# Side steps of attention and of a feed-forward chain put at other places in a fused sandwich kernel

### What is the reference?

```python
x = x + ln(attention(ln(x)))   # causal, 16 heads of 16, 4 key heads, rotary, bf16
x = x + ln(ffn(ln(x)))         # silu(x W1^T) * (x W3^T), Hadamard over 1024, W2
x = x + ln(ln(x) @ (Wr + Wc) + bias)   # 256 x 256 decay matrices
x = x + ln(experts(ln(x)))     # 8 experts, all computed, weighted by the router
# attention
p = softmax(where(causal, q @ k.T * D ** -0.5, min))
out = (p @ v) @ Wo
# router
inh = sigmoid(x @ Wr / temperature)
distance = abs(inh - 1 / e)
weights = exp(-distance / 0.1) * in_zone      # else the best two by exp(-distance / 0.3)
weights = weights / max(sum(weights), 1e-8)
# experts
h = silu(x @ Wg[e]) * (x @ Wu[e])
out = sum(weights[e] * (h @ Wd[e]))
```

### Which lines change?

In attention, the projections of block 2 go from stage 3 to stage 4 and those of block 3 to later turns of stage 7; rotations, layernorm tiles and weight preparation move with them. The output projection of block 0 goes from stage 4 to stage 5, and `norm` one turn earlier. In stage 15 the layernorm of the FFN's first input starts one turn later, and its transposes (`x1T`, 0) go from turn 11 to turn 16. In the FFN, the rules of `ffn_plan` are replaced by a table, `HALVES`, that names the half unit of each step of each chain: half 2n comes after `gu` n, half 2n+1 after `down` n-2. A layernorm there has three steps instead of two: statistics (`ls`), the root on GpSimd (`rs`, which was part of `ls`), and the application (`lf`).

```diff
--- before.py
+++ after.py
@@ -23,6 +23,7 @@
 
 
 
+import collections
 from contextlib import ExitStack
 
 import concourse.bass as bass
@@ -132,27 +133,27 @@
     return groups
 
 
-QKV_AT = {0: (1, 1, (2, 3, 4, 5)), 3: (2, 0, (1, 2, 4, 4)), 7: (3, 4, (5, 6, 7, 8))}
+QKV_AT = {0: (1, 1, (2, 3, 4, 5)), 4: (2, 1, (5, 7, 8, 9)), 7: (3, 6, (7, 8, 9, 10))}
 BESIDE = {
     0: [(1 + t + ROPE_AFTER, ("rope", 1, t)) for t in range(TB)],
     1: [(1, ("ln_stats", ("in", 2))), (2, ("ln_apply", ("in", 2))), (3, ("ln_tile", 2, 0)), (4, ("ln_tile", 2, 1))],
     2: [(2, ("ln_tile", 2, 2)), (3, ("ln_tile", 2, 3)), (3, ("ln_stats", ("in", 3)))],
-    3: [(4, ("ln_apply", ("in", 3))), (4, ("rope", 2, 0))],
-    4: [(1, ("rope", 2, 1)), (4, ("zero", 2)), (9, ("rope", 2, 2))],
-    5: [(1, ("rope", 2, 3)), (9, ("ln_tile", 3, 0)), (11, ("ln_tile", 3, 1))],
-    6: [(1, ("ln_tile", 3, 2)), (3, ("ln_tile", 3, 3)), (9, ("prep13", 0))],
-    7: [(1, ("prep13", 1)), (9, ("rope", 3, 0))],
-    8: [(1, ("zero", 3)), (3, ("rope", 3, 1)), (9, ("rope", 3, 2))],
-    9: [(2, ("rope", 3, 3)), (9, ("prep13", 2))],
+    3: [(4, ("ln_apply", ("in", 3)))],
+    4: [(4, ("zero", 2)), (9, ("rope", 2, 0)), (11, ("rope", 2, 1))],
+    5: [(1, ("rope", 2, 2)), (9, ("rope", 2, 3))],
+    6: [(1, ("ln_tile", 3, 0)), (2, ("ln_tile", 3, 1)), (9, ("ln_tile", 3, 2)), (10, ("ln_tile", 3, 3))],
+    7: [(1, ("prep13", 0)), (11, ("zero", 3))],
+    8: [(1, ("rope", 3, 0)), (4, ("rope", 3, 1)), (8, ("rope", 3, 2)), (17, ("rope", 3, 3))],
+    9: [(2, ("prep13", 1)), (9, ("prep13", 2))],
     10: [(2, ("prep13", 3)), (17, ("hadamard", 0))],
     11: [(10, ("w2T", 0, 0)), (12, ("w2lo", 0, 0)), (13, ("w2T", 0, 1)), (15, ("w2lo", 0, 1))],
     12: [(1, ("hadamard", 1)), (14, ("decay", 0))],
     13: [(1, ("decay", 1)), (5, ("w2T", 1, 0)), (7, ("w2lo", 1, 0)), (9, ("w2T", 1, 1)), (11, ("w2lo", 1, 1)),
          (14, ("decay", 2))],
     14: [(1, ("ln_stats", ("post", 0))), (3, ("ln_apply", ("post", 0))), (3, ("x1", 0)), (16, ("decay", 3))],
-    15: [(7, ("ln_stats", ("ffn", 0))), (8, ("ln_stats", ("post", 1))), (9, ("ln_apply", ("ffn", 0))),
-         (10, ("ln_apply", ("post", 1))), (10, ("x1", 1)), (11, ("x1T", 0)), (12, ("ln_stats", ("post", 2))),
-         (14, ("ln_apply", ("post", 2))), (14, ("x1", 2))],
+    15: [(8, ("ln_stats", ("ffn", 0))), (10, ("ln_apply", ("ffn", 0))), (11, ("ln_stats", ("post", 1))),
+         (13, ("ln_apply", ("post", 1))), (13, ("x1", 1)), (14, ("ln_stats", ("post", 2))),
+         (16, ("ln_apply", ("post", 2))), (16, ("x1", 2)), (16, ("x1T", 0))],
 }
 
 
@@ -200,13 +201,13 @@
 
         if s:
             at(3, ("oT", s - 1))
-            at(4, ("norm", s - 1))
+            at(3, ("norm", s - 1))
         if s + 2 < NS:
             at(max(n // 2 - 1, 1), ("qT", s + 2))
-        if g == 0 and s:
-            at(6, ("aT", qb - 1))
-            at(7, ("y", qb - 1, 0))
-            at(9, ("y", qb - 1, 1))
+        if s in (G + 1, 2 * G, 3 * G):
+            at(6, ("aT", s // G - 1))
+            at(7, ("y", s // G - 1, 0))
+            at(9, ("y", s // G - 1, 1))
         if g == 2 and qb + 1 < NB:
             at(KEYS if qb else 0, ("kT", qb + 1, 0))
             at(KEYS + 2 if qb else 1, ("kT", qb + 1, 1))
@@ -246,109 +247,71 @@
               ("ln_stats", ("post", NB - 1)), ("ln_apply", ("post", NB - 1)), ("x1", NB - 1)]
 
 
+HALVES = {
+    "last": (0, 2, 2, 5, 9, 11, 14, 20),
+    ("split_gu", 0): (14,),
+    ("split_gu", 1): (28,),
+    ("split_gu", 2): (32,),
+    ("split_gu", 3): (50,),
+    ("split_gu", 4): (52,),
+    ("split_gu", 5): (55,),
+    ("split_gu", 6): (78,),
+    ("split_gu", 7): (82,),
+    ("split_dn", 0): (61,),
+    ("split_dn", 1): (73,),
+    ("split_dn", 2): (80,),
+    ("split_dn", 3): (88,),
+    ("input", 1): (2, 3, 11),
+    ("input", 2): (15, 17, 28),
+    ("input", 3): (33, 37, 45),
+    ("ffn", 0): (18, 20, 21, 22, 23, 24),
+    ("ffn", 1): (35, 36, 38, 39, 41, 43),
+    ("ffn", 2): (51, 52, 52, 57, 58, 62),
+    ("ffn", 3): (67, 70, 72, 73, 74, 74),
+    ("mix", 0): (24, 27, 29, 32, 36, 36, 39, 39, 41),
+    ("mix", 1): (58, 58, 63, 65, 66, 66, 67, 70, 70),
+    ("mix", 2): (90, 91, 92, 95, 96, 97, 98, 101, 101),
+    ("mix", 3): (123, 124, 125, 128, 131, 131, 133, 134, 134),
+    ("route", 0): (42, 42, 45, 48, 50, 51, 52, 53, 55, 57, 58, 62, 64, 65),
+    ("route", 1): (74, 74, 76, 81, 83, 83, 83, 83, 84, 85, 86, 90, 90, 91),
+    ("route", 2): (103, 103, 108, 111, 113, 114, 115, 115, 117, 118, 119, 123, 123, 128),
+    ("route", 3): (136, 137, 141, 144, 146, 147, 148, 149, 150, 151, 152, 156, 156, 163),
+    ("out", 0): (98, 101, 101, 103, 105, 106),
+    ("out", 1): (131, 135, 135, 137, 138, 139),
+    ("out", 2): (161, 164, 167, 170, 178, 178),
+    ("out", 3): (195, 195, 195, 195),
+}
+
+
 def ffn_plan():
 
 
...
-
-    SPLITS = {C0 + 4 * e: ("split_gu", e) for e in range(E - 2)}
-    SPLITS.update({NU0: ("split_dn", 0), NU0 + 3: ("split_dn", 1), NU0 + 5: ("split_gu", E - 2),
-                   NU0 + 7: ("split_dn", 2), NU0 + 9: ("split_gu", E - 1), NU0 + 11: ("split_dn", 3)})
-    TAKE = ("x1T", "yT", "x2T", "mix", "x3T", "route", "routeT", "wT", "yT2", "lf")
+    def norm(what, b):
+        return [[("ls", (what, b))], [("rs", (what, b))], [("lf", (what, b))]]
+
+    chain = {"last": [[it] for it in LAST_BLOCK] + [[("gate",)]]}
+    for j in range(E):
+        chain["split_gu", j] = [[("split_gu", j)]]
+    for j in range(E // 2):
+        chain["split_dn", j] = [[("split_dn", j)]]
+    for b in range(1, NB):
+        chain["input", b] = [[("ln_stats", ("ffn", b))], [("ln_apply", ("ffn", b))], [("x1T", b)]]
+    for b in range(NB):
+        chain["ffn", b] = [[("evac", b)], [("yT", b)]] + norm("f", b) + [[("add", ("f", b))]]
+        chain["mix", b] = norm("m", b) + [[("x2T", b)], [("mix", b)]] + norm("d", b) + [[("add", ("d", b))]]
+        chain["route", b] = (norm("e", b) + [[("x3T", b)], [("route", b)], [("routeT", b)], [("route_exp", b)]] +
+                             [[("weigh", b, k)] for k in range(4)] + [[("wT", b)], [("rows", b, 0)], [("rows", b, 1)]])
+        chain["out", b] = ([[("evac2", b)], [("yT2", b)]] if b < NB - 1 else []) + norm("z", b) + [
+            [("add", ("z", b)), ("store", b)]]
+    at = collections.defaultdict(list)
+    for name, groups in chain.items():
+        for items, half in zip(groups, HALVES[name]):
+            at[half] += items
     plan = []
...
     for n in range(NU + 2):
-        if n >= NU0 - NEXT_ROUTE and (n - NU0 + NEXT_ROUTE) % UB == 0 and (n - NU0 + NEXT_ROUTE) // UB + 1 < NB:
-            b = (n - NU0 + NEXT_ROUTE) // UB + 1
-            chains.append([slot, mixing(b) + before_experts(b)])
-        if NU0 + UB < n < NU and (n - NU0) % UB == 1:
-            plan.append(("rows", (n - NU0) // UB, 1))
-        if n < NU:
-            plan.append(("gu", n))
-            if n in SPLITS:
-                plan.append(SPLITS[n])
-        run_slot()
-        if n >= 2:
-            plan.append(("down", n - 2))
-            k = n - 2
-            if k < NU0 and k % C0 == C0 - 1:
-                b = k // C0
-
-                chains.append([0, after_ffn(b) + (mixing(0) + before_experts(0) if b == 0 else [])])
-                if b + 2 < NB:
-                    chains.insert(0, [0, rows(b + 2)])
-            elif k >= NU0 and (k - NU0) % UB == UB - 1:
-                b = (k - NU0) // UB
-                chains.insert(0, [0, after_experts(b)])
-        run_slot()
-    while chains:
-        run_slot()
+        plan += ([("gu", n)] if n < NU else []) + at.pop(2 * n, [])
+        plan += ([("down", n - 2)] if n >= 2 else []) + at.pop(2 * n + 1, [])
+    assert not at
     return plan
 
 
@@ -1270,8 +1233,8 @@
                 kind = it[0]
                 if kind == "ln_stats":
                     root_bf(pool, lnb[it])
-                elif kind == "ls":
-                    k = lnf[it]
+                elif kind == "rs":
+                    k = lnf[("ls", it[1])]
                     pool.wait_ge(S["stats_ready"], k + 1)
                     link(g.tensor_scalar(vef[:, k % 3, :], mvf[:, k % 3, :, 1], EPS, None, ALU.add))
                     ins = g.tensor_tensor(rsf[:, k % 3, :], vef[:, k % 3, :], minus_half[:], ALU.pow)
```

More of the change, by code:

```diff
@@ L246 @@
               ("ln_stats", ("post", NB - 1)), ("ln_apply", ("post", NB - 1)), ("x1", NB - 1)]
-def ffn_plan():
[L255 to L263, removed]
-    SPLITS = {C0 + 4 * e: ("split_gu", e) for e in range(E - 2)}
-    SPLITS.update({NU0: ("split_dn", 0), NU0 + 3: ("split_dn", 1), NU0 + 5: ("split_gu", E - 2),
-                   NU0 + 7: ("split_dn", 2), NU0 + 9: ("split_gu", E - 1), NU0 + 11: ("split_dn", 3)})
-    TAKE = ("x1T", "yT", "x2T", "mix", "x3T", "route", "routeT", "wT", "yT2", "lf")
-    plan = []
[L270 to L325, removed]
-    for n in range(NU + 2):
-        if n >= NU0 - NEXT_ROUTE and (n - NU0 + NEXT_ROUTE) % UB == 0 and (n - NU0 + NEXT_ROUTE) // UB + 1 < NB:
```

(23 more changed lines are left out.)

### What does the profiler show before the change?

How to read it: one execution, slowest core, us unless ns; L and a number is a source line. 1 busy time by engine, 2 the same in 40 slices (tenths; PEclk the granted TensorE clock), 3 DMA queues, 4 the chain that set the end, 5 groups by cost and what they waited for, 6 DMA issues and landing times.

```text
span 875.7 us, 14154 instructions
## 1 busy us (share of the span) xinstructions
PE 745.8 (85%) x5340; PEld 480.0 (55%) x5340; DVE 598.3 (68%) x1062; ACT 508.8 (58%) x677; POOL 414.6 (47%) x483
## 2 busy tenths in 40 slices
PE   2776888778887788877799989889989999999995
PEld 1443343323332332323278767677778788788885
DVE  5789799899989999987257555638654664562213
ACT  2465688588886788897854456344434434443322
POOL 5032462433130504060935764547466665756663
PEclk9999799799998999999999999999999999999998
DMA  4001002100010000001000100221020011002000
GB/s 107 1 1 26 1 1 74 49 1 1 2 49 25 2 1 1 2 11 39 1 2 24 49 25 1 94 75 49 24 98 1 25 50 49 24 1 97 25 1 24
DMA packets 20162, 24.80 MB, mean 28 GB/s; under 512 B 3168, under 2 KB 18528, under 8 KB 19072
## 3 DMA queue, kind: packets, MB, share of 16 engines
q1 hardware_dynamic: 20096, 23.91, 8.7%
HBM read 20.17 MB, written 2.16 MB: 26 GB/s over the span
## 4 chain that ended last, share of the span: by engine, by line
PE 48%; DVE 31%; ACT 8%; issue 8%; POOL 4%; DMA 1%; SPq 0%; ACTq 0%; POOLq 0%; DVEq 0%
DVE pmax L854 18%; PE pair L1618 5%; PE pair L1619 5%; PE pair L1620 5%; ACT pexp L948 4%; PE pair L1078 4%; PE pair L1060 3%; PE pair L1583 3%; PE pair L1579 2%; PE pair L1580 2%; PE pair L1612 2%; PE pair L1613 2%; PE tail L1099 2%; PE tail L1651 2%; DVE bn6f L1451 1%
## 5 line engine op out<-in xcount | busy, mean ns | idle before, releaser
L854 DVE TENSOR_REDUCE pmax<-pair 128x2 f32<-128x1024 f32 (+2 forms) x290 | 304.1, 1097 | 36.6 <-PE pair L1060 23.3
L948 ACT ACTIVATE pexp<-pair 128x1024 bf16<-128x1024 f32 x273 | 272.5, 1021 | 59.1 <-PE pair L1078 26.4
L1426 DVE TENSOR_TENSOR act<-act,pair 128x512 f32<-128x512 f32 x96 | 65.7, 684 | 172.1 <-ACT act L1335 171.9
L1266 POOL TENSOR_TENSOR hid<-act,hid 128x512 fp32r<-128x512 f32 x96 | 127.1, 1325 | 83.1 <-ACT hid L1307 83.1
L1078 PE MATMUL pair<-qmt,kz 64*128 64x512 bf16 (+3 forms) x640 | 117.4, 368 | 31.4 <-DVE pmax L854 25.1
L1060 PE MATMUL pair<-kz,qt 64*128 64x512 bf16 (+3 forms) x640 | 119.2, 377 | 22.1 <-ACT pexp L948 11.9
L1307 ACT ACTIVATE hid<-act 128x512 fp32r<-128x512 f32 x96 | 60.5, 631 | 131.9 <-POOL act L1295 109.4
L686 POOL CAST qtok<-negm 128x16 bf16<-128x16 f32 (+1 forms) x17 | 4.2, 249 | 236.8 <-DVE negm L867 219.1
L1295 POOL TENSOR_TENSOR act<-act,wb 128x512 f32<-128x512 f32 x62 | 83.7, 1350 | 45.4 <-DVE act L1426 45.3
L1335 ACT ACTIVATE act<-pair 128x512 f32<-128x512 f32 x96 | 56.9, 593 | 57.9 <-PE pair L1620 35.8
L1078 PEld LDWEIGHTS pair<-qmt,kz 64*128 64x128 bf16 x640 | 35.4, 94 | 96.7 <-issue 87.4
(11 more groups left out here) (222 smaller groups left out, 1459.8 us busy)
## 6 DMA issues: line engine op xcount, KB each, us to landing
wb<-router_rows SPq DMA_DIRECT2D x8, 1024.0 KB, 4.7
stage<-in_wg SPq DMA_DIRECT2D x8, 256.0 KB, 2.7
stage<-in_wu SPq DMA_DIRECT2D x8, 256.0 KB, 3.0
stage<-in_wd SPq DMA_DIRECT2D x8, 256.0 KB, 5.2
kz<-kstack SPq DMA_DIRECT2D x12, 128.0 KB, 2.5
out_x<-x SPq DMA_DIRECT2D x3, 512.0 KB, 3.1
x<-in_x SPq DMA_DIRECT2D x4, 256.0 KB, 3.6
stage<-in_w1t SPq DMA_DIRECT2D x2, 512.0 KB, 5.4
```

The source lines that it names most:

```text
L854: ins = nc.vector.tensor_reduce(pmax[s % 2][:, R * t + pr:R * t + pr + 3:2, c], ps[:, :, at:at + w], AX.X, ALU.max)
L948: nc.scalar.activation(pexp[n % PEXP][:, :, 0:w], pair[score_no[it] % 3][:, :, 0:w], ACT.Exp, scale=DH ** -0.5).then_inc(S["exp_done"], 1)
L1266: g.tensor_tensor(hid[n % 3][1][:], act_s[n % 3][:], hid[n % 3][0][:].bitcast(F32), ALU.subtract).then_inc(S["lo_done"], 1)
```

### What were the times without the change?

| | |
|---|---|
| median of three runs | 876.5 us |
| profiled execution | 877.47 us |
| its span | 875.7 us |
| PE busy | 745.8 us (85%) |
| DVE busy | 598.3 us (68%) |
| ACT busy | 508.8 us (58%) |
| POOL busy | 414.6 us (47%) |
| `pmax` L854, DVE | 304.1 us in 290 |
| `pexp` L948, ACT | 272.5 us in 273 |
| `hid` L1266, POOL | 127.1 us in 96, 1325 ns each |

### Did it help?

Faster: a run takes 3.0% less time than it did.

The changed kernel takes 850.6 us (median of four runs, 848.24 to 850.97) against 876.9 us for the kernel before beside it: a ratio of 0.9697, 95% interval 0.9677 to 0.9717, 26 us faster. The time lies 2.4 us under the range. The profiled execution is the quickest of the four (848.24 us at a mean granted clock of 0.983; the others 850.6 to 851.0 at 0.964 to 0.966), and the one of the kernel before took 877.47 us, 0.6 us above its median, so the two traces show 3 us more gain than the medians.

What follows compares the result with a forecast made beforehand. Attention was taken as bound by VectorE's maxima and ScalarE's exponentials, the FFN by TensorE. From 876.5 us, 3 us for the end of attention and 12 us for the FFN come off: 861.5 us, range 853 to 870.

Steps and rivals of the forecast that it cites:

- side work of attention counted as nothing: Attention: moving normalisation, rotation and projections to other turns removes no work, so 0 us was counted, except at attention's end.
- The end of attention: 400 to 440 us, ScalarE 9.4 us idle: the wait of the FFN input's transposes mostly goes, 3 us back.
- The FFN: 520 to 650 us: of 14.3 us TensorE idle plus 5.2 us lost clock, 19.5 us, 12 us come back.
- the load's order: FFN: first down weights' load, 7.52 us in the chain, now issued before the router rows' transfers; no separate gain given.
- the crowded slots: FFN: side steps crowding in-order queues cause the 7.5 and 4.1 us waits for low halves; no separate gain given.
- the root's slot: FFN: new slots separate statistics from the reciprocal root, named among the reasons for the gain; no separate size given.
- the cost of the packed splits: FFN: three expert splits within five half units should give some wait back on GpSimd, so only 12 of 19.5 us.
- The way to the other side: Late key and query transposes stall scores about 4 us in three blocks, FFN gains only 6: 882 us; chance slower 0.08.

### Why the prediction missed

**The main cause.** The kernel got 26 us faster, 850.6 us against a forecast of 861.5 (853 to 870), because of order alone. 12.2 us come from attention (863.6 us with the new attention order and the old FFN, 875.8 before) and 14.5 us from the FFN. In attention the cause is one PSUM buffer that all its side steps share. Before, TensorE waited 3.0 us for it at the end of stage 3 and 2.2 us at the end of stage 7, 8.2 us over attention, with the scores queued behind; the granted clock was 0.59 of full speed from 84 to 100 us and 0.74 from 150 to 170 us. The buffer was held until `norm`, the normalisation of the attention output, had read it. With `norm` put one turn earlier into the kernel before and nothing else changed, these waits were gone, the clock there was 0.89 and 1.00, and the kernel took 864.0 us against 875.8 (ratio 0.9868): 11.8 us, the most that any single edit brought. With an early load added that proved worth nothing, a second kernel took 863.9 us.

**The step that failed: side work of attention counted as nothing.** The prediction took VectorE's 94 us in 100 from 300 to 400 us as the limit of all of attention and priced the moves at 0, since no work is removed. That stretch is nearly full in both kernels (94.4 and 92.5 us). The gain lies ahead of it, in stages that the prediction did not open: of the 9.6 us by which the last maximum comes earlier, 7.7 us are there by the end of maxima that stood at 173.2 us and now stands at 165.5. In the timed runs this term is 12.2 - 4.1 = 8.1 us. It makes the larger part of the miss of 11 us; the FFN (2.5 us) and the end of attention (1.1 us) make the rest.

The change has two cures for one wait: the moves of projections, rotations and tiles alone gave 7.2 us (868.7 us) and cut the waits for the buffer from 8.2 to 2.9 us; `norm` alone gave 11.8; all together with the new end gave 12.2. So the 11.8 us are what early `norm` is worth in the kernel before. In the changed kernel it was not taken out alone; 868.7 us less the 4.1 us of the new end is an estimated 864.6 us, so that beside the moves it would bring about 1 us, which is within the scatter of these runs. And beside an early `norm` the moves cost 3 to 6 us, which were not traced to one step.

**The end of attention: right, 3 us forecast and 4.1 measured.** With the FFN input's layernorm and transposes later in stage 15, the time from the last maximum to the last exponential is 23.5 us; in the kernels that keep the old stage 15 it is 27.5 to 27.7 us. The wait that the prediction named, of these transposes for the normalisation, was 2.7 us on TensorE and is gone.

**The FFN: right in direction and near in size, 12 us forecast, 14.5 us by the timed runs (15.5 in the traces).** The prediction counted 14.3 us of idle TensorE and 5.2 us of lost clock from 520 to 650 us (taken over TensorE's busy time alone, the clock's share is 4.5). In the changed kernel TensorE idles 3.5 us there. Of the reasons given, the load's order and the crowded slots held, the root's slot did not, and the cost of the packed splits did not show:

- The first down weights' load, now ahead of the router rows, is worth 5.9 us: with load and rows put back to the old order, the changed kernel took 854.9 us, its load lasted 7.22 us and the mixing product waited 4.9 us. But in the old plan the early load gave nothing (863.9 us with it, 864.0 without), so what it is worth depends on the slots around it.
- The slots of the chain steps of the first blocks are worth 6 us: with these steps at their old places the changed kernel took 857.6 us. The down product's waits for GpSimd's low part of the activations were 6.1 us in place of 3.0; one of them, 2.8 us, stood behind two roots in a row, and the granted clock fell to 0.50 after it. The waits and an estimated 1.7 us of clock make 5.5 of the 6.2 us in the trace.
- The root on GpSimd in a slot of its own, which the prediction named as a gain, shows no gain: with the roots put back beside their statistics the waits for the low part stayed at 3.0 us, and the FFN took 0.9 us longer in the trace. The time was 850.5 us against 850.6, though its ratio of 0.9734 (0.9689 to 0.9778) alone would leave room for 0 to 7 us.
- The three splits within five half units (a half unit is the slot behind one product), for which the prediction held some microseconds back, cost nothing that shows: with all twelve splits and the load at their old places the changed kernel took 855.0 us, 7.6 us more in the trace, so that the eleven others together are a gain of 1.7 us.

These parts, 6.0, 5.9 and 1.7 us, make 13.6 of 14.5 to 15.5 us, each taken out of the changed kernel by itself; that they add was not tested, and the last 1 to 2 us were not traced to one step.

**The way to the other side** that the prediction named (its terms give 876.5 + 12 - 6 = 882.5 us, put as 882) was moved projections that reach the key transposes late and stall the scores by 4 us in each of three blocks. No such stalls came: in the changed kernel no single wait of TensorE from 60 to 412 us is longer than 1.8 us, and the moves cost 3 to 6 us in all, and only beside an early `norm`.

### What carries over to other kernels?

When several side steps share one buffer, look for the matrix engine waiting for the reader of that buffer, and then for where the reader stands in its own engine's order: moving the reader up by one turn was worth 11.8 us, moving the writers 7.2. A busy share of 94% in one stretch says nothing about the next one; price a reordering by the longest single waits of every stage and add what the clock loses after them. Here two cures of one wait did not add, and one cure was worth 5.9 us among the new slots and nothing among the old: test each alone in the old kernel and each taken out of the new one. And where times scatter by several microseconds, count the stretch that was changed from its own first instruction in the trace.

### What did the runs show of the hardware?

One wait of 3.0 us on TensorE in the kernel before was followed by 12 us at a granted clock of 0.50 (1.2 GHz), from 88 to 100 us, though TensorE was busy 10.2 us of them. The stage of maxima from 85.56 to 109.15 us took 23.6 us, and 17.5 us in both runs in which only `norm` was early in attention. How much of the 6.1 us is the wait and how much the clock was not separated. The clock also fell without that wait, but for a shorter time: in one run with `norm` early TensorE was busy 2.3 us of the 4 from 84 to 88 us, and from 88 to 92 us the clock was 0.62 and 0.52. In six traces of the new attention order it was 0.68 to 0.83 from 84 to 100 us.

Six executions of the same attention order reach the end of maxima near 85 us between 81.8 and 86.0 us, while from there to the last one they take 314.1 to 316.8 us: more of the scatter of the last maximum comes from the first 86 us than from all that follows.

A 256 KB load took 7.22 us when it was issued right behind two transfers of 1024 KB, and 2.8 to 3.0 us when it was issued away from them. The changed kernel still has such loads behind the row transfers, 7.0 us in the median of two, and TensorE does not wait for them.

That one late instruction holds all later ones of VectorE, ScalarE or GpSimd is also what the Trainium skill states ("Perfetto Trace Analysis", Tensor Engine Instruction: these three are strict queues, while TensorE may only pull weight loads forward); the trace of the kernel before agrees, where `norm` ran at 86.8 us though its input was there at 82.1 us, as VectorE still had maxima ahead of it.
